# An attention layer on small matmuls: narrower stationaries, clearing on two engines, longer runs in a transfer, another order at the end

**Profiler page.** The page is one execution under the profiler, slowest core; times in us unless marked ns, Lnnn a source line. Parts: engine busy times, 40 slices in busy tenths (PEclk is TensorE's granted clock), DMA queues, the critical chain, the costliest instruction groups (busy, mean ns, idle before and its releaser), DMA issues.

```text
span 574.1 us, 25306 instructions; the slowest of 8 cores (568.5 to 574.1 us)
## 1 busy us (share of the span) xinstructions
PE 519.5 (90%) x10888; PEld 415.9 (72%) x10888; DVE 312.3 (54%) x710; ACT 324.3 (56%) x545; POOL 274.1 (48%) x429
## 2 busy tenths in 40 slices
PE   0299999999999999999999999999999999999322
PEld 0277777777887777877788877787777887778222
DVE  1413446665556665566555566556665556554531
ACT  0147776666676665766667666666666676665100
POOL 3401564455555544444545554544455555544510
PEclk9999999999999999999999999999999999999755
DMA  8910015544555444654455555455544542223333
GB/s 237 338 70 3 3 35 171 153 152 138 168 164 167 152 149 137 169 174 143 141 162 165 164 168 147 146 147 154 186 133 143 166 131 91 95 95 94 107 105 117
DMA packets 36606, 80.08 MB, mean 139 GB/s; under 512 B 5648, under 2 KB 19984, under 8 KB 36496
## 3 DMA queue, kind: packets, MB, share of 16 engines
q1 hardware_dynamic: 36352, 77.62, 43.8%
q10 hardware_dynamic: 144, 0.85, 0.6%
HBM read 34.41 MB, written 29.36 MB: 111 GB/s over the span
## 4 chain that ended last, share of the span: by engine, by line
PE 89%; SPq 3%; DMA 3%; POOL 2%; DVE 2%; issue 1%; DVEq 0%; ACT 0%; POOLq 0%
PE ps_e L662 22%; PE ps_v L599 22%; PE ps_h L651 18%; PE ps_o L614 12%; PE ps_m L641 9%; SPq L243 3%; PE ps_m L626 2%; PE ps_m L633 2%; DMA const<-in_consts 2%; PE ps_m L634 1%; PE ps_m L627 1%; DMA att_bd<-att_t 1%; DVE att_t L518 1%; POOL att_bd L273 1%; POOL hbd L272 1%
## 5 line engine op out<-in xcount | busy, mean ns | idle before, releaser
L526 DVE SCALAR_TENSOR_TENSOR res<-ps_o,o_bias,xt 128x448 f32<-128x448 f32 x128 | 81.7, 680 | 183.8 <-PE ps_o L614 183.8
L364 ACT ACTIVATE hbd<-ps_h,h_bias,gscale 64x896 f32<-64x896 f32 x128 | 139.4, 1089 | 62.7 <-PE ps_h L651 61.0
L662 PEld LDWEIGHTS ps_e<-xt,hbd 128*64 128x64 f32 x4096 | 124.9, 138 | 41.8 <-issue 41.7
L662 PE MATMUL ps_e<-xt,hbd 128*64 128x28 f32 x4096 | 131.8, 220 | 0.0
L599 PE MATMUL ps_v<-wts,xt 64*128 64x64 f32 x2048 | 129.8, 277 | 0.0
L599 PEld LDWEIGHTS ps_v<-wts,xt 64*128 64x128 f32 x2048 | 120.9, 190 | 3.7 <-issue 1.3
L299 POOL TENSOR_TENSOR cg<-cent,g_all 128x448 f32<-128x448 f32 x32 | 36.4, 1137 | 160.2 <-DVE cent L492 160.2
L651 PE MATMUL ps_h<-xt,wts 128*128 128x448 f32 x256 | 112.6, 563 | 0.0
L614 PE MATMUL ps_o<-att_bd,vs 56*64 56x56 f32 x4096 | 79.4, 229 | 25.7 <-DMA att_bd<-att_t 20.6
L614 PEld LDWEIGHTS ps_o<-att_bd,vs 56*64 56x64 f32 x4096 | 70.7, 143 | 31.3 <-DMA att_bd<-att_t 21.7
L373 ACT ACTIVATE vs<-ps_v 128x1024 f32<-128x1024 f32 x64 | 65.5, 1023 | 36.3 <-PE ps_v L599 32.6
(11 more groups left out here) (57 smaller groups left out, 419.7 us busy)
## 6 DMA issues: line engine op xcount, KB each, us to landing
xt<-in_x_t SPq DMA_DIRECT2D x64, 512.0 KB, 5.1
out_t<-res SPq DMA_DIRECT2D x64, 448.0 KB, 2.9
att_bd<-att_t SPq DMA_DIRECT2D x256, 56.0 KB
const<-in_consts ACTq DMA_DIRECT2D x1, 833.0 KB, 9.2
```

The source lines that it names most:

```text
L364: nc.scalar.activation(hbd[batch(b), q % 2, :, b, 0:ROWS].rearrange("p (y h) w -> p y h w", y=SIDES), ps_h[batch(b), :, 0:HALF].rearrange( ...
L526: nc.vector.scalar_tensor_tensor(out=res[:, q % RES_SLOTS].rearrange("p (i c w) -> p i c w", c=2, w=DATA)[:, :, c], in0=ps_o[:, c, 0:HALF] ...
L662: e = nc.tensor.matmul(ps_e[FOUR * c:FOUR * (c + 1), m * ROWS:(m + 1) * ROWS], hbd[:, q % 2, 2 * g + j].rearrange("p b w -> p (b w)"), col ...
```

**Timings so far.**

| what | value |
|---|---|
| time, median of 3 runs | 584.99 us (579.6 to 585.8) |
| the profiled execution's own time | 575.89 us |
| its span, on its slowest core | 574.1 us |
| TensorE matmuls busy | 519.5 us, 90% of the span |
| VectorE, ScalarE, GpSimd busy | 54%, 56%, 48% |
| chain that ended last, by engine | TensorE 89%, SyncE's queue 3%, transfers 3%, GpSimd 2%, VectorE 2% |
| chain that ended last, by line | energies 22%, V 22%, q-k product 18%, output products 12%, mixing 9% |
| TensorE idle for `att_bd`'s transfers | 20.6 us in 3 waits, the longest 7.3 us |
| TensorE idle for `mean_sq`, for the constants | 11.7 us in 1 wait, 10.0 us in 1 wait |

**Reference program.**

```python
n = group_norm(x, groups=32)                       # pairs of channels
q, k, v = n @ Wq.T + bq, n @ Wk.T + bk, n @ Wv.T + bv
energy  = einsum('bcqd,bckd->bcqk', q, k)          # 14 x 14 for each batch element and channel
energy1 = einsum('al,bclv->bcav', w_c, energy)
energy1 = layer_norm(energy1) * ln_g + ln_b        # over the last axis, 14 long
att     = softmax(energy1 / sqrt(64))
out     = x + einsum('bcal,bclv->bcav', att, v)
```

**Change tried.** Six things are changed. V's stationary is cut from 128 to 120 columns. The energies' stationary is cut from 64 to 60 columns, and their moving operand is widened from 28 to 32, so that the energies lie 32 columns apart in PSUM. The attention buffers are laid out anew so that a move has one run of 2 KB on each partition where it had two of 1 KB. `hbd` is cleared by VectorE and `att_bd` by GpSimd before the constants are waited for; `ps_e` is cleared in the place of `ps_o`. The layer norm's weights are sent once (14 columns) and scaled later. In the last steps, without new statistics, VectorE does a result after the rest of its step.

```diff
+    WIDE = QUAD                            # 32
+    TALL = QUAD * (SETS - 1) + ROWS        # 60
+    V_ROWS = FOUR + DATA                   # 120
-        en = sb("en", [P, 2, UNIT, N, PAIR, SEQ])
+        en = sb("en", [P, 2, 2, UNIT, BLOCKS, PAIR, SEQ])
-        att_t = sb("att_t", [P, 2, UNIT, N, QUAD])
-        att_bd = sb("att_bd", [P, BD_SLOTS, UNIT, SETS, 2, BLOCKS, QUAD])
+        att_t = sb("att_t", [P, 2, 2, UNIT, BLOCKS, QUAD])
+        att_bd = sb("att_bd", [P, BD_SLOTS, SETS, 2, UNIT, BLOCKS, QUAD])
...
-                            sp.dma_start(att_bd[to:to + ROWS, k, :, b, j],
-                                         att_t[rows:rows + ROWS, u % 2, :, BLOCKS * j:BLOCKS * (j + 1)]
+                            sp.dma_start(att_bd[to:to + ROWS, k, b, j].rearrange("p u i w -> p (u i w)"),
+                                         att_t[rows:rows + ROWS, u % 2, j].rearrange("p u i w -> p (u i w)")
                                          ).then_inc(att_moved[k], DMA)
...
-            pool.wait_ge(const_loaded, DMA)
-            nc.gpsimd.tensor_scalar(g_all[:].rearrange("p n k -> p (n k)"), part["ln_g"], SCALE / 2, None,
-                                    ALU.mult).then_inc(scaled, 1)
-            nc.gpsimd.tensor_scalar(b_all[:].rearrange("p n k -> p (n k)"), part["ln_b"], SCALE, None,
-                                    ALU.mult).then_inc(scaled, 1)
-            nc.gpsimd.memset(hbd[:], 0.0).then_inc(cleared, 1)
             nc.gpsimd.memset(att_bd[:], 0.0).then_inc(cleared, 1)
-            pool.wait_ge(scaled, 2)
             pool.wait_ge(cleared, CLEARED)
+
+            def scaled_norm_weights():
+                pool.wait_ge(const_loaded, DMA)
+                nc.gpsimd.tensor_scalar(g_all[:], part["ln_g"].unsqueeze(1).to_broadcast([P, NB, SEQ]), SCALE / 2,
+                                        None, ALU.mult).then_inc(scaled, 1)
+                nc.gpsimd.tensor_scalar(b_all[:], part["ln_b"].unsqueeze(1).to_broadcast([P, NB, SEQ]), SCALE,
+                                        None, ALU.mult).then_inc(scaled, 1)
+                pool.wait_ge(scaled, 2)
...
+                if q == -1:
+                    scaled_norm_weights()
...
-                nc.scalar.activation(en[:, q // UNIT % 2, q % UNIT].rearrange("p n s k -> p (n s k)"),
-                                     ps_e[:, 0:HALF], ACT.Copy).then_inc(en_ready, 1)
+                nc.scalar.activation(en[:, q // UNIT % 2, :, q % UNIT].rearrange("p j i s k -> p j i (s k)"),
+                                     ps_e[:, 0:N * WIDE].rearrange("p (j i w) -> p j i w", j=2, w=WIDE)[:, :, :, 0:ROWS],
+                                     ACT.Copy).then_inc(en_ready, 1)
...
-                nc.scalar.activation(vs[:, q % V_SLOTS].rearrange("p b i e -> p b (i e)"), ps_v[:],
+                nc.scalar.activation(vs[0:V_ROWS, q % V_SLOTS].rearrange("p b i e -> p b (i e)"), ps_v[0:V_ROWS],
                                      ACT.Copy).then_inc(vs_ready, 1)
...
         def _(dve):
+            nc.vector.memset(hbd[:], 0.0).then_inc(cleared, 1)
             nc.vector.memset(ps_m[:], 0.0).then_inc(cleared, 1)
-            nc.vector.memset(ps_o[:], 0.0).then_inc(cleared, 1)
+            nc.vector.memset(ps_e[:], 0.0).then_inc(cleared, 1)
...
-                if has(q - O_LAG):
+                if has(q - O_LAG) and has(s):
                     result(q - O_LAG)
...
+                    if has(q - O_LAG) and not has(s):      # at the end of the even and of the odd branch
+                        result(q - O_LAG)
...
-                        v = nc.tensor.matmul(ps_v[:, b, i * EMB:(i + 1) * EMB],
-                                             columns(q, 2 * i * FOUR, 2 * FOUR)[batch(b)],
+                        v = nc.tensor.matmul(ps_v[0:V_ROWS, b, i * EMB:(i + 1) * EMB],
+                                             columns(q, 2 * i * FOUR, V_ROWS)[batch(b)],
                                              wts[batch(b), q % W_SLOTS, P:P + EMB], start=True, stop=True)
...
-                            e = nc.tensor.matmul(ps_e[FOUR * c:FOUR * (c + 1), m * ROWS:(m + 1) * ROWS],
-                                                 hbd[:, q % 2, 2 * g + j].rearrange("p b w -> p (b w)"),
-                                                 columns(q, g * FOUR + j * ROWS, ROWS), start=True, stop=True)
+                            e = nc.tensor.matmul(ps_e[FOUR * c:FOUR * c + TALL, m * WIDE:(m + 1) * WIDE],
+                                                 hbd[:, q % 2, 2 * g + j].rearrange("p b w -> p (b w)")[:, 0:TALL],
+                                                 columns(q, g * FOUR + j * ROWS, WIDE), start=True, stop=True)
...
-              "bq": (emb, 1), "bv": (P, 1), "ln_g": (P, nb * seq), "ln_b": (P, nb * seq), "half": (P, nb * PAIR)}
+              "bq": (emb, 1), "bv": (P, 1), "ln_g": (P, seq), "ln_b": (P, seq), "half": (P, nb * PAIR)}
```

More of the change, by code:

```diff
@@ L56, in conv_preact_kernel @@
     assert NP % UNIT == 0 and NP % GN_PAIRS == 0 and UNIT == GN_PAIRS and GROUPS == 2 * BLOCKS
+    WIDE = QUAD
+    TALL = QUAD * (SETS - 1) + ROWS
+    V_ROWS = FOUR + DATA
+    assert N * WIDE <= 512
     assert SETS * EMB == P and ROWS <= QUAD and DATA <= FOUR and HALF <= 448 and UNIT * N * SEQ <= 448
@@ L517, in transpose_attention @@
                     dve.wait_ge(att_moved[u % BD_SLOTS], moves(u - 2))
-                nc.vector.transpose(att_t[:, u % 2].rearrange("p u n c -> p (u n c)"),
+                nc.vector.transpose(att_t[:, u % 2].rearrange("p j u i c -> p (j u i c)"),
                                     att[:].rearrange("p n c -> p (n c)")).then_inc(att_t_ready, 1)
@@ L580, in _ @@
                         group_variance(q + 3)
+                    if has(q - O_LAG) and not has(s):
+                        result(q - O_LAG)
         @block.tensor
@@ L615, in outputs @@
                                                  vs[rows, q % V_SLOTS, b, i],
-                                                 att_bd[rows, u % BD_SLOTS, q % UNIT, b, :, i, 0:ROWS],
+                                                 att_bd[rows, u % BD_SLOTS, b, :, q % UNIT, i, 0:ROWS],
                                                  start=True, stop=True)
@@ L641, in mixing @@
                     m = nc.tensor.matmul(mixed, part[f"mix{s}"],
-                                         en[:, u % 2, :, :, s].rearrange("p u n k -> p (u n) k"),
+                                         en[:, u % 2, :, :, :, s].rearrange("p j u i k -> p (j u i) k"),
                                          start=s == 0, stop=s == PAIR - 1)
@@ L724, in packed @@
     put("bv", np.tile(bv, SETS)[:, None])
-    put("ln_g", np.tile(ln_g, nb)[None, :])
-    put("ln_b", np.tile(ln_b, nb)[None, :])
+    put("ln_g", ln_g[None, :])
+    put("ln_b", ln_b[None, :])
     half = np.stack([(row % QUAD) // seq == s for s in range(PAIR)], 1).astype(np.float32)
```

**Outcome.** New time over old: 0.9625, so faster.

The changed kernel takes 557.39 us (median of 4 runs, 554.74 to 559.85) against 583.65 us for the kernel before in the same comparison. The ratio is 0.9625, with a 95% interval from 0.9577 to 0.9673: some 22 us faster. The ratio and its interval count only executions in which no die (four of the eight cores) was in its slower state, so the ratio is not the quotient of the two medians.

The account below looks back on a forecast made before the run. TensorE's matmuls, bound by loading stationaries, were taken to set the time from 40 to 520 us, chains of other engines before and after. 585 - 10 (middle) - 10 (start) - 13 (end) = 552 us, between 538 and 566.

Parts of the forecast that it names:

- the middle's: Steady steps: cutting stationaries to 120 and 60 columns shortens V and the energies, since loading stationaries bounds; 10 us counted.
- the start's: Start: clearing on two engines from the beginning and half the constants let the chain start about 9 us in; 10 us.
- The feared price of the wider moving operand: Energies in the steady steps: moving 32 columns instead of 28 may eat part of the 15 us saving; 10 us counted.
- The 15 us by the ratio of columns: Steady steps: narrower stationaries save up to 6%, 0.12 us each of energies and V, over 64 steps.
- the 10 us that were counted: Steady steps: the saving entered in the sum, lowered from 15 us because the wider moving operand might eat part.
- The end: Last steps: three exposed attention moves issue faster, 12 us, and the transpose leaves the path, 1 us; 13 us in all.
- If a 2 KB run issues like the store, each move gains 4.1 us, three 12 us: End: eight issues per move, 0.85 us each, would fall towards the store's 0.34 us; 12 us over three exposed moves.
- The order at the end: Last steps: taking the transpose off the path gives under 1 us each time; 1 us in all.
- The strongest way to slower: Energies go by moving columns, adding 18 us; V gains nothing, issues cost as before; 592 us. Slower overall got 0.02.

**Why the prediction was right in sum and wrong in one term.**

Predicted were 552 us, between 538 and 566; measured were 557.39. The direction held, and of the three terms the middle's and the start's.

**The main cause of the gain is the narrower stationaries.** They were forecast to save 10 us, on the ground that loading the stationary operand bounds the small matmuls. Measured: an energies group fell from 1.98 to 1.88 us and V from 1.93 to 1.83, 12.5 us in the middle stage (from the first V to the last), over half of the 23.6 us by which the mean core's span fell. With both stationaries put back to 128 and 64 columns the middle stage grew by 14.2 us and the kernel took 568.39 us. As far as the runs go the ground held too: the time follows the stationary's columns, and with 60 of them the energies took 1.88 us whether they moved 28 or 32 columns. That the loading itself is the cost, and not something else that grows with those columns, was argued and not tested apart. The feared price of the wider moving operand was nil. The 15 us by the ratio of columns were too much, since 6% fewer columns saved only 5% of the time, and the 10 us that were counted were too little: 12.5 lies midway. From the differences, a stationary column costs about 0.4 ns for each instruction in both groups (0.10 us / 64 instructions / 4 columns; 0.10 us / 32 / 8).

The Trainium skill, TensorE: Matmul & The Clock Gate, section LDWEIGHTS (loading the stationary operand), says that a load goes by its columns and not by its rows, and gives columns / 1.2 in ns. The traces agree with the first: a column costs the same 0.4 ns in the energies, with 128 rows, and in V, with 64. By the second a column of one load would cost 0.83 ns, and the load records come near it: a load of V is recorded as 188 ns with 128 columns and as 182 with 120 (medians), one of the energies as 138 ns with 64 and 135 with 60, 0.75 ns a column both times. An instruction costs half of that. This fits loads that overlap, since V's start every 60 ns, and the matmuls of either group take turns on two tiles (a tile is the part of TensorE that a small matmul occupies); but no run changes the number of tiles, so the half is not shown to come from there.

The Trainium skill, TensorEngine Tiling, section Instruction Overhead, says that matmuls with a moving operand of up to some 60 columns take equally long; 28 and 32 columns did, at 1.88 us.

**The start was right.** Forecast were 10 us, because GpSimd scaled the norm weights and cleared two buffers one after the other, after the constants had arrived. Measured were 10.3 us; with the old clearing put back the first V came 8.3 us later, and the other 2.0 us are what is left for the smaller constants (they arrived at 7.76 us instead of 9.99). The norm weights' scaling now begins at 14.88 us, and no wait of TensorE for GpSimd comes after it.

**The end was wrong: 13 us were forecast, 0.8 us came.** The attention goes from one place to another on the chip in units of eight transfers, and a store to memory was taken for the measure of what issuing one of them costs. The step that failed is "If a 2 KB run issues like the store, each move gains 4.1 us, three 12 us". The end, from the start of the last V on, went only from 49.3 to 48.5 us in the mean of the cores. An issue of a move went only from 0.85 to 0.79 us with its gap, though it had half as many runs, while a store with 128 partitions issues in 0.34. Eight issues went from 6.81 to 6.33 us, 1.4 us in three moves; with the old order of results put back and all else as changed, the end was 1.6 us shorter than in the kernel before. The prediction took the length and number of runs for the difference between the two, but they differ in more: 28 partitions against 128, and both ends of a move lie on the chip. With the moves widened to 32 partitions, in one run, an issue fell to 0.63 us and the end got 3.0 us shorter, so the count of partitions is one part of it; what the rest is, no run shows.

The Trainium skill, DMA: Bandwidth & Descriptors, section Why a DMA increments its semaphore by 16 and not by 1, says that a transfer is spread over the largest number of engines up to 16 that divides the slowest dimension of both of its ends. For 28 partitions that would be 14 engines, for 32 or 128 it would be 16. The fall from 0.79 to 0.63 us goes the same way; no run shows how many engines took part.

**The order at the end was forecast to bring 1 us, and brought nothing.** VectorE does a step's result after its transpose there, so that the move behind the transpose starts sooner. On its own ground the step was right: a cycle from move to move got shorter. In a cycle of the kernel before, the output products started 12.75 us apart (551.35 and 564.10), in the changed kernel with the old order 12.27 (532.71 and 544.98), with the new one 11.61 (531.55 and 543.16). What the prediction left out is the price ahead of those cycles. With the transpose ahead of the result, the result is late, and TensorE waits for it longer and more often: 11.7 us in 5 waits on three cores and 6.4 or 6.5 us in 4 on the other five, against 4.5 us in 3 on every core with the old order. Together with the waits for moves that is about 24 us in all three cases. With the old order and everything else as changed, the kernel took 556.11 us against 557.39, the same within the intervals. Its end was 0.8 us shorter in the mean, nearly all of it on those three cores (49.3 to 49.5 us with the new order); on the other five the end takes 47.5 to 48.0 us with either order.

**The strongest way to slower did not come about.** It put the kernel at 592 us if the energies went by their moving columns, and they did not.

**The total** is 5 us above the forecast: 12 us are missing at the end, 2.5 us came on top in the middle, and the kernel before came out 1.3 us lower, at 583.65 us. That would leave 8 us above; the other 3 lie between the medians, which differ by 26.3 us, and the stages of one profiled run each, which differ by 23.6. The interval of the ratio allows 19 to 25 us. With 12 of the 33 us forecast missing at the end, that the total came within 5 us was partly luck: the middle's 2.5 us and the differences between runs lay on the other side.

**What to carry to other kernels.**

Where many small matmuls each bring a stationary of their own, read their start-to-start time and change the columns of one operand at a time: the operand that the times follow is the one worth trimming. Here the other could be widened from 28 to 32 columns for free; how far that goes was not measured. Compare only groups that share as many tiles: the output products, with four, take 17 ns for an instruction (1.09 us for 64), though their stationary had 64 columns like that of the energies, which took 30.9 ns with two. Price a transfer's issue from a transfer of the same shape and the same two ends, not from another one on the same queue. Before an operation is put ahead of another in an engine's program, ask who waits for the one that is put back: here a result behind a transpose kept a PSUM buffer that TensorE wanted.

**What was not expected of the hardware.**

TensorE sometimes stops for up to 3 us in the middle of the steady stage with no wait that the profile can name. TensorE's timeline of the changed kernel's slowest core:

```profile
90.59 0.91 PE L627 MATMUL ps_o<-att_bd,vs 56*64 56x56 f32 x44
94.43 0.89 PE L627 MATMUL ps_o<-att_bd,vs 56*64 56x56 f32 x20 [2.92 <-issue]
95.25 0.58 PE L646 MATMUL ps_m<-gshift,aw 128*128 128x2 f32 x2
95.69 0.57 PE L647 MATMUL ps_m<-gshift,const 128*128 128x2 f32 x2
96.12 3.33 PE L654 MATMUL ps_m<-en,const 128*128 128x448 f32 x4
```

The stop itself is 2.92 us, and after it the mixing takes 3.33 us where it takes 1.75. The granted clock is 1.00 from 28 to 80 us, 0.50 from 94 to 100 us, which is the lower of TensorE's two levels (1.2 and 2.4 GHz), and 1.00 again from 100 us on. So this stop cost more than it lasted. This core's middle stage was the longest of the eight, 482.9 us against 476.6 on the quickest, and the whole time is that of the slowest core. Such stops are not bound to this core. On core 0 of the same run TensorE stopped for 1.28 us ahead of the last 20 instructions of a group of output products, at 91.70 us; on one core of the run whose energies move 28 columns it stopped at the same place for 2.87 us, at 93.75 us, and on one core of the run with the old clearing put back for 3.20 us, at 102.24 us, some 8 us later like the whole start. In the middle stage of the kernel before the longest was 1.38 us. So the place seems to belong to the program; the cause is not known.

The clock shows at the end too. On the slowest core the wait of 1.26 us for a result is followed by a mixing of 2.50 us, at a granted clock of 0.67 from 511 to 514 us. On core 6 the same wait is followed by one of 1.77 us, at 1.00 from 506 to 510 us:

```profile
505.89 1.16 PE L627 MATMUL ps_o<-att_bd,vs 56*64 56x56 f32 x64 [1.26 <-DVE res L535]
506.97 1.77 PE L654 MATMUL ps_m<-en,const 128*128 128x448 f32 x4
```

The end stage took 49.5 us on the slowest core and 47.7 on core 6. Why the clock fell there on three cores and not on the other five, no run shows.
